# Mixture of experts: 64 full tiles and four of 64-row units in place of 71 tiles

### Which function is being tuned?

```python
logits = x_flat @ router_w + router_b
probs = softmax(logits)
top_w, top_idx = top_k(probs, 2)
comb = sum(top_w[..., None] * one_hot(top_idx, E), axis=1)
for e in range(8):
    h = gelu(x_flat @ expert_up[e].T)          # 256 -> 1024
    output += comb[:, e:e+1] * (h @ expert_down[e].T)   # 1024 -> 256
```

### What does the change do?

`NTILE` goes from 71 to 68. Tiles 56 to 59 (`PAIRS`) hold units of 64 rows, each of an expert of its own: two in the first three, one in the last. Each expert has its full tiles, and one unit for a remainder of up to 64 rows; the tables are made over 16 boundaries (8 experts' full tiles, 8 units) instead of 8. For a unit both products run on 64 moving columns with the expert's weights stationary; the second one so yields the result turned (width on partitions), in PSUM columns 0 to 255. ScalarE copies it to SBUF, TensorE transposes it two steps later, VectorE weighs it. A tile of two units is loaded with two transfers of 64 rows and scattered twice, with the rows of the other unit sent to dump rows.

```diff
-NTILE = 71
+NTILE = 68
+PAIRS = range(56, 60)
-XROWS = E * REG + (NTILE - TOK * 2 // 128) * 128
+XROWS = E * REG + 128
...
+        def turned(g):
+            return (g - LAG - 9) // 8 if g >= LAG and (g - LAG) % 8 == 1 else -1
+        def rows_of(j):
+            if j not in PAIRS:
+                return ((0, 0, 128),)
+            return ((0, 0, 64), (1, 64, 64)) if j < PAIRS[-1] else ((0, 0, 64),)
...
+                    for h, r0, nr in rows_of(j):
+                        n = 0
+                        for dk in range(2):
+                            for hw, hx in ((0, 0), (0, 1), (1, 0)):
+                                off = 512 * fm + 256 * dk + 128 * hw
+                                t = e.matmul(upb(j, k)[:, 128 * (fm % 4) + r0:128 * (fm % 4) + r0 + nr], WU[:, bass.ds(reg[j, h] * 4096 + off, 128)],
+                                             XTs[:, r, hx, dk, r0:r0 + nr], start=n == 0, stop=n == 5)
+                                n += 1
...
+                    else:
+                        for h, r0, nr in rows_of(i):
+                            for ob_c in range(2):
+                                n = 0
+                                for hw, hx in ((0, Hh), (0, Hl), (1, Hh)):
+                                    off = 512 * fk + 256 * hw + 128 * ob_c
+                                    t = e.matmul(yb[r][:, 128 * ob_c + r0:128 * ob_c + r0 + nr], WD[:, bass.ds(reg[i, 2 + h] * 4096 + off, 128)],
+                                                 hx[:, r, 128 * fk + r0:128 * fk + r0 + nr], start=(fk, h, ob_c, n) == (0, 0, 0, 0), stop=fk == 7 and n == 2,
+                                                 skip_group_check=True)
+                                    n += 1
...
+                i = turned(g)
+                if i in PAIRS:
+                    w.wait_ge(fy1.sem, fy1.at(i))
+                    for ob_c in range(2):
+                        t = e.transpose(yb[i % 2][:, 256 + 128 * ob_c:384 + 128 * ob_c], yt[:, i % 2, 128 * ob_c:128 * ob_c + 128], idf)
+                    t.then_inc(fyt.sem, 1)
...
+                link(e.tensor_tensor(te8, each_(bounds), groups, ALU.is_le))
+                link(e.tensor_reduce(TE[:, :], te8, AX.X, ALU.add))
...
+                link(e.tensor_tensor(te8, te8, each_(step), ALU.mult))
+                link(e.tensor_reduce(RB[:, :], te8, AX.X, ALU.add))
...
+                    e.tensor_scalar(Yf[:, i % NY, :], yb[i % 2][:, 256:512], ix[:, i % NX, 1:2], None, ALU.mult).then_inc(fy.sem, 1)
...
+                        e.activation(yt[:, r, :], yb[r][:, 0:256], ACT.Copy).then_inc(fy1.sem, 1)
...
+                    for h, r0, nr in rows_of(i):
+                        if h:
+                            w.wait_ge(l_y[i % NY], y_at(i) - 16)
+                        e.indirect_dma_start(
+                            out=out, out_offset=bass.IndirectOffsetOnAxis(ap=row_nos(i, h), axis=0), in_=Yf[:, i % NY, :], in_offset=None,
+                            bounds_check=TOK + 127, oob_is_err=True, compute_op=ALU.add).then_inc(l_y[i % NY], 16)
...
+            for p in (0, 64):
+                row = e.value_load(RBi[p:p + 1, j - EARLY:j - EARLY + 1], min_val=0, max_val=XROWS - 128)
+                e.dma_start(XS[p:p + 64, j % NX, :], xs[bass.ds(row, 64), :]).then_inc(l_xs[j % NX], 16)
```

More of the change, by code:

```diff
@@ L30 @@
 ONES = float(np.array([0x3F803F80], np.uint32).view(np.float32)[0])
-C_ID, C_MASK, C_U, C_SEL, C_M0, C_M1, C_TOK, C_EK, C_J, C_DUMP, C_RB, C_S0, C_IN, C_DN, C_END = (
-    0, 128, 256, 384, 416, 417, 418, 450, 458, 529, 530, 538, 540, 544, 552)
+C_ID, C_MASK, C_U, C_SEL, C_M0, C_M1, C_TOK, C_EK, C_J, C_DUMP, C_RB, C_S0, C_IN, C_DN, C_POS, C_STEP, C_SIDE, C_END = (
+    0, 128, 256, 384, 416, 417, 418, 450, 458, 474, 475, 483, 485, 489, 497, 549, 565, 566)
 class Signal:
@@ L352, in build @@
         RB = sb("RB", [128, NF], F32)
-        t8 = sb("t8", [128, 8, E], F32)
-        t8i = sb("t8i", [128, E], I32)
+        t8 = sb("t8", [128, 15, E], F32)
+        t8i = sb("t8i", [128, 2, E], I32)
+        TX = sb("TX", [128, 2, NF], F32)
+        PI = sb("PI", [128, len(PAIRS), 2], I32)
         cni = sb("cni", [128, E], I32)
-        te8 = sb("te8", [128, 67, E], F32)[:, 0:NF, :]
-        spare = sb("spare", [128, 168], F32)
+        spare = sb("spare", [128, 528], F32)
         WD = sb("WD", [128, E * 4096], BF)
@@ L370, in build @@
         SD = sb("SD", [128, 3, 4, 256], F32, cb)
+        te8 = SD[:, 2, :, :].rearrange("p a c -> p (a c)")[:, 0:NF * 2 * E].rearrange("p (j c) -> p j c", c=2 * E)
         cb.close()
@@ L524, in build @@
         parts = 8 * NTILE + LAG
+        fyt = sig("fyt", [(j,) for j in PAIRS])
+        def turned(g):
+            return (g - LAG - 9) // 8 if g >= LAG and (g - LAG) % 8 == 1 else -1
         within = len(of(bsteps, "moe")) - 1
+        def rows_of(j):
+            if j not in PAIRS:
+                return ((0, 0, 128),)
+            return ((0, 0, 64), (1, 64, 64)) if j < PAIRS[-1] else ((0, 0, 64),)
         def upb(j, k):
@@ L537, in xs_at @@
         def xs_at(j):
-            return 16 * (j // NX + 1)
+            return 16 * (j // NX + 1) + (16 if j >= PAIRS[0] and j % NX <= PAIRS[-1] % NX else 0)
         def y_at(j):
-            return 16 * (j // NY + 1)
+            return 16 * sum(len(rows_of(i)) for i in range(j % NY, j + 1, NY))
         ZS, ZD = pairs[0], pairs[1]
@@ L929, in load8 @@
                 e.reg_load(own, TEie[0:1, j:j + n] if j < EARLY else TEi[0:1, j - EARLY:j - EARLY + n])
-                return {j + k: e.snap(own[k], min_val=0, max_val=7) for k in range(n)}
+                found = {(j + k, 0): e.snap(own[k], min_val=0, max_val=7) for k in range(n)}
+                if j == PAIRS[0]:
+                    n = len(PAIRS)
+                    own_b = hands[(j + 8) % 16:(j + 8) % 16 + n]
+                    e.reg_load(own_b, TEi[64:65, j - EARLY:j - EARLY + n])
+                    found.update({(j + k, 1): e.snap(own_b[k], min_val=0, max_val=7) for k in range(n)})
+                    found.update({(j + k, 2 + h): e.snap(o[k], min_val=0, max_val=7) for h, o in enumerate((own, own_b)) for k in range(n)})
+                return found
             def part(g):
@@ L964, in part @@
                     hsl = slice(128 * fk, 128 * fk + 128)
-                    e.matmul(yb[r][:, 0:512], Hh[:, r, hsl], WD[:, bass.ds(reg[i] * 4096 + 512 * fk, 512)], start=fk == 0, stop=False,
-                             skip_group_check=True)
-                    t = e.matmul(yb[r][:, 0:256], Hl[:, r, hsl], WD[:, bass.ds(reg[i] * 4096 + 512 * fk, 256)], start=False, stop=fk == 7,
+                    if i not in PAIRS:
+                        e.matmul(yb[r][:, 0:512], Hh[:, r, hsl], WD[:, bass.ds(reg[i, 0] * 4096 + 512 * fk, 512)], start=fk == 0, stop=False,
                                  skip_group_check=True)
+                        t = e.matmul(yb[r][:, 0:256], Hl[:, r, hsl], WD[:, bass.ds(reg[i, 0] * 4096 + 512 * fk, 256)], start=False, stop=fk == 7,
+                                     skip_group_check=True)
[7 more added lines that the diff above has]
+                                                 hx[:, r, 128 * fk + r0:128 * fk + r0 + nr], start=(fk, h, ob_c, n) == (0, 0, 0, 0), stop=fk == 7 and n == 2,
+                                                 skip_group_check=True)
+                                    n += 1
                     if fk == 7:
                         t.then_inc(fdn.sem, 1)
+                i = turned(g)
[4 more added lines that the diff above has]
+                    t.then_inc(fyt.sem, 1)
                 if fm == KF1 and j + 1 < NTILE:
@@ L1260, in vector_tables, with each_ @@
         def vector_tables(e, w, link, n):
+            flat = t8[:, :, :].rearrange("p k c -> p (k c)")
+            early, sizes, ends, bounds, nxt, held, step = (flat[:, 8 * a:8 * b] for a, b in ((1, 2), (2, 4), (4, 6), (6, 8), (8, 10), (10, 12), (12, 14)))
+            pairs_end, first_row = flat[:, 112:113], flat[:, 113:114]
+            place_ = CF[:, C_POS:C_POS + NF]
+            groups = place_.rearrange("p (j a) -> p j a", a=1).broadcast_to([128, NF, 2 * E])
+            def each_(v):
+                return v.rearrange("p (a c) -> p a c", a=1).broadcast_to([128, NF, 2 * E])
@@ L1262, in vector_tables @@
             if n == 0:
                 e.tensor_copy(cni[:, :], CNT).then_inc(t_ci, 1)
[L1264 to L1269, removed]
@@ L1270, in vector_tables @@
-                link(e.tensor_tensor(t8[:, 2, :], t8[:, 2, :], t8[:, 5, :], ALU.subtract))
-                e.scalar_tensor_tensor(t8[:, 6, 0:7], t8[:, 5, 1:8], 128.0, t8[:, 6, 0:7], ALU.mult, ALU.add)
-            elif n == 1:
[L1273 to L1279, removed]
-            else:
-                link(e.tensor_tensor(te8[:, :, :], te8[:, :, :], over(t8[:, 3, :], NF), ALU.mult))
+                e.tensor_copy(early[:, 0:1], PMe[:, 0:1])
@@ new lines, in vector_tables @@
```

(77 more changed lines are left out.)

### What did one profiled run look like?

One profiled execution on the slowest core, in us unless ns is written; L12 is line 12 of the kernel. 1 busy time (PEld: TensorE's weight loads), 2 busy tenths in 40 slices (PEclk: granted clock), 3 DMA queues, 4 the chain that ended last, 5 costly groups with the idle time before them and its releaser, 6 DMA issues.

```text
span 1012.6 us, 31655 instructions
## 1 busy us (share of the span) xinstructions
PE 899.2 (89%) x11877; PEld 667.7 (66%) x11966; DVE 614.3 (61%) x1340; ACT 484.3 (48%) x810; POOL 527.2 (52%) x660
## 2 busy tenths in 40 slices
PE   4898898989897778989889888899999999999995
PEld 3566666666665545666556676687877878787783
DVE  4766676776676435676777765655555555555553
ACT  3556666766565445545554554233333333333331
POOL 2545655664655334457787876643434343444342
PEclk8999999999997878778897899999999999999998
DMA  9112333244234644345554433343333333333322
GB/s 288 47 38 59 83 110 103 75 92 128 75 83 124 139 153 138 100 126 167 166 168 136 129 89 81 81 91 49 50 48 50 49 49 49 51 51 49 51 32 24
DMA packets 133198, 92.97 MB, mean 92 GB/s; under 512 B 75712, under 2 KB 114112, under 8 KB 132928
## 3 DMA queue, kind: packets, MB, share of 16 engines
q1 hardware_dynamic: 119760, 73.10, 26.6%
q0 software_dynamic: 13296, 17.83, 10.4%
HBM read 54.65 MB, written 37.32 MB: 91 GB/s over the span
## 4 chain that ended last, share of the span: by engine, by line
PE 60%; DVE 11%; ACT 8%; DMA 6%; issue 5%; POOL 3%; SPq 3%; another core or an unknown queue 0%; DVEq 0%; POOLq 0%; ACTq 0%
PE pair L951 18%; PE pair L965 9%; PE pair L967 7%; PE pair L680 3%; PE pair L666 3%; PE pair L822 3%; PE pair L644 3%; DMA o_scr<-On 2%; DMA STG<-wup_in 2%; PE pair L836 2%; PE pair L693 2%; DVE SD L1147 2%; POOL sm L1571 1%; PE pair L917 1%; PE pair L840 1%
## 5 line engine op out<-in xcount | busy, mean ns | idle before, releaser
L951 PE MATMUL pair<-XTs,WU 128*128 128x128 bf16 x3408 | 285.3, 220 | 12.5 <-issue 6.2
L951 PEld LDWEIGHTS pair<-XTs,WU 128*128 x3408 | 238.7, 98 | 81.3 <-issue 18.3
L1608 POOL DMA_INDIRECT out_d<-XB x71 | 115.2, 1622 | 210.3 <-DVE XB L1313 190.9
L1484 ACT ACTIVATE Hf<-pair 128x512 f32<-128x512 f32 x142 | 84.9, 598 | 223.1 <-PE pair L951 209.0
L965 PE MATMUL pair<-WD,Hh 128*128 x479 | 181.1, 379 | 0.0
L1304 DVE CAST Hh<-Hf 128x512 bf16<-128x512 f32 x142 | 64.1, 451 | 171.6 <-ACT Hf L1484 163.1
L967 PE MATMUL pair<-WD,Hl 128*128 x568 | 154.7, 272 | 5.1 <-issue 0.2
L1529 POOL TENSOR_SCALAR_AFFINE_SELECT PT<-PT 128x512 f32<-128x512 f32 (+1 forms) x96 | 74.7, 792 | 63.2 <-ACT PT L1342 57.0
L1306 DVE TENSOR_TENSOR Hl<-Hf,Hh 128x512 bf16<-128x512 f32 x142 | 99.7, 702 | 4.9
L1037 DVE TENSOR_REDUCE mxn<-pair 128x4 f32<-128x1024 f32 x64 | 75.2, 1216 | 27.5 <-PE pair L625 27.5
L1147 DVE TENSOR_TENSOR SD<-pair,SD 128x1024 f32<-128x1024 f32 x48 | 58.7, 1222 | 51.3 <-ACT SD L1426 29.8
(11 more groups left out here) (241 smaller groups left out, 1826.0 us busy)
## 6 DMA issues: line engine op xcount, KB each, us to landing
XB<-xs_scr SPq DMA_DIRECT2D x71, 130.0 KB
STG<-wup_in SPq DMA_DIRECT2D x32, 256.0 KB, 5.0
q_scr<-SPL SPq DMA_DIRECT2D x16, 512.0 KB, 3.9
STG<-wdn_in SPq DMA_DIRECT2D x32, 256.0 KB, 2.8
o_scr<-On SPq DMA_DIRECT2D x32, 128.0 KB, 4.1
Mm<-o_scr SPq DMA_DIRECT2D x16, 256.0 KB, 3.0
CnT<-ctxt_in SPq DMA_DIRECT2D x16, 256.0 KB, 4.7
CX<-ctx_in SPq DMA_DIRECT2D x16, 256.0 KB
```

The source lines that it names most:

```text
L951: t = e.matmul(upb(j, k)[:, 128 * (fm % 4):128 * (fm % 4) + 128], WU[:, bass.ds(reg[j] * 4096 + off, 128)], XTs[:, r, hx, dk, :], start=n ...
L1484: e.activation(Hf[:, r, hs], upb(j, k), ACT.Gelu).then_inc(gel.sem, 1)
L1608: e.indirect_dma_start(out=out, out_offset=bass.IndirectOffsetOnAxis(ap=XS[:, i % NX, 256:257].bitcast(I32), axis=0), in_=Yf[:, i % NY, :] ...
```

### How long did it take before?

| | us |
|---|---|
| median of three runs | 1011.04 (1009.83 to 1020.5) |
| the profiled execution | 1014.33, span 1012.6 |
| TensorE matmuls busy | 899.2 (89%) |
| VectorE busy | 614.3 (61%) |
| GpSimd busy | 527.2 (52%) |
| ScalarE busy | 484.3 (48%) |

### What happened to the run time?

New time over old: 1.0247, so slower.

The changed kernel takes 1037.72 us, median of ten runs (1034.56 to 1042.54), against 1012.21 for the kernel before in its ten; the ratio is 1.0247 with a 95% interval from 1.022 to 1.0275. It is 2.5% slower. The profiled execution took 1036.9 us, its span is 1035.1.

The account below looks back on a forecast made before the run. TensorE was taken to set the pace over the last 370 us, with scatters binding the very end. Its 14 us gain, less 2 us for tables and some 3 for scatters, made net 9: 1002 us, 8 times in 10 between 996 and 1010.

Parts of the forecast that it names:

- The full tiles that go out: TensorE in the experts' part: seven full tiles taken out, at 5.53 us each, save 38.7 us.
- The matmuls of the units: TensorE in the four unit tiles: 32 ns a matmul, 24.6 us in sum with transposes, so TensorE gains 14 us.
- The tables: VectorE ahead of the hidden values: four wide passes grow from 440 to 832 elements, about 0.5 us each, 2 us.
- The scatters: Unit tiles: seven in a row at 4.57 us, 32 us against 24.6; queue falls 7 us behind, some 3 us stay.
- The way to the other side: Unit tiles: 64-column matmuls with loads take no less than 128-column ones, 1015 us; slower by over 1% had chance 0.10.

### Why was the prediction wrong?

The prediction was 1002 us, 9 us faster, in a range from 996 to 1010; measured were 1037.7, 25.5 us slower than the kernel before.

In what follows a unit is 64 rows of one expert. A step is an eighth of a tile on TensorE: the matmuls of the first product of one tile and of the second product of the tile ahead of it. A scatter is the indirect DMA that adds a tile's result to the output.

**The cause.** TensorE's queue computes each weight address that depends on the expert with a register instruction of its own, and in the units these came mostly 124 ns apart. Seven full tiles have 7 x 8 x 5 = 280 of them, the seven units 7 x 8 x 8 = 448. The trace of the kernel before has them too, of two kinds, one for each product:

```profile
L951 PEldq FUSED_REGOPS  x2272: 46/46/51, 584.3 to 996.6; - x190
L965 PEldq ALU_OP  x568: 32/32/42, 591.3 to 999.8; - x190
```

A FUSED_REGOPS is followed by the next register instruction after 124 ns there, an ALU_OP after 112 to 113. So in a full tile the five computations of a step need an estimated 4 x 124 + 113 = 609 ns of its 660 ns and hide behind matmuls of 128, 256 and 512 columns; in a step on two units sixteen take 2.0 us, and nothing hides them. The main cause is shown from both sides: with constant weight addresses in the unit tiles (those of one expert, so the choice of the expert is left out), and the same number of matmuls, loads and columns, a step fell from 2.08 to 0.70 us and the kernel from 1037.7 to 1008.0 us; with 192 more address computations in eight full tiles of the kernel before, and no change of the products, it rose from 1011.4 to 1037.35 us.

**The full tiles that go out** were forecast at 5.53 us each, 38.7 us, from the time between two scatters. That held: in every run the usual time between scatters of full tiles was 5.50 us, and the mean over tiles 20 to 53 was 5.6, by which seven are 39.2 us.

**The matmuls of the units** were forecast at 32 ns each, 24.6 us for all units with their transposes, so that TensorE would gain 14 us. The 32 ns came from a row of 16-column matmuls with a 128x128 weight load each. This is the step that failed. That row has no register instruction, as its weights lie at constant addresses, and the units' lie at computed ones; the computing of the addresses was put at nothing. With it a matmul took 87 ns. The array needs no more than was forecast: with constant addresses it was 29 ns, and TensorE then gained 14.8 us. Both are counted to TensorE's last matmul from the scatter of tile 53, the third tile ahead of the units: 90.2 us before, 75.4 with constant addresses, and 112.2 in the changed kernel, a loss of 22 us. From a gain of 14 to a loss of 22 are 36 us, as much as the whole miss.

The Trainium skill, in "TensorE: Matmul & The Clock Gate", section "Back-to-back issue gap", puts the isolated space between matmuls, with no budget for weight loads, at the columns divided by 2.4 plus 2.5 ns at the full clock, by which 64 columns make 29 ns, an estimate from that page. The run with constant addresses agrees, with 29 ns, though each of its matmuls has a load; the changed kernel's 87 ns don't come from that gap. The same section of the Trainium skill has about 81 ns a matmul for a stream of loads and 128-column matmuls. The full tiles' steps here differ, with 56 ns from one start to the next ((0.50 us - 219 ns) / 5 in a group of six, each with its load), and the measurement decides.

**The tables**, which VectorE makes ahead of the hidden values, were forecast at 2 us more. The three scatters next to them took 2.3 us longer with the wide tables, in each of four traces. That this reaches the end is not shown: up to the scatter of tile 53 two traces with the narrow tables differ by 2.7 us between them, and one of them is no faster there than the traces with the wide ones.

**The scatters** were forecast to fall 7 us behind, at 4.57 us each, and to leave 3 us at the end. In the changed kernel they left nothing: the products were so slow that only a short queue formed at the end of the unit tiles, which was gone three tiles later, and from TensorE's last matmul to the end it is 11.6 us, as before. Where the matmuls were fast, with constant addresses, the scatters did queue and 7.3 us of the gain were lost behind the last matmul; in a row they came 4.9 us apart on average. So the mechanism was right, its size over twice as large as forecast, and it was hidden here by the greater loss.

**The way to the other side** that was named, narrow matmuls with their loads as slow as 128-column ones, had the right sign, and the wrong mechanism and size: it put 1015 us. The range of the forecast stopped at 1010 us, and slower by over 1% had a chance of 0.10. Loads did hide behind 64 columns, at 29 ns, and 128 columns instead of 64 in the unit tiles left the time where it was (1034.4 us). The limit lay in the instruction stream ahead of the array.

**The half clock**, which the prediction didn't speak of, is no rival. The granted clock fell from 1.00 to 0.50 (2.4 to 1.2 GHz) within the unit tiles, and as many matmuls started in 4 us after it (47 to 49) as ahead of it (46 to 48). With 128 columns instead of 64 the clock stayed at 1.00 in these tiles, and TensorE's last matmul still came 112.1 us behind the scatter of tile 53.

### What carries over to other kernels?

Before matmuls are cut into narrower ones, count what each brings in the instruction stream: a price from a row holds only for the same kind of address, and an operand at a computed address brings an instruction that busy time and idle time don't show. Compare the starts of matmuls with the view of their line, which counts these instructions. A step whose computations are just hidden (an estimated 609 of 660 ns here) has no room for three more.

### What was not expected of the hardware?

The kernel before stands an estimated 50 ns a step from the limit by addresses: 192 more register instructions in it cost 26 us. And the granted clock fell to 0.50 some 16 us into the unit tiles, with 64-column matmuls about 85 ns apart, and stayed at 1.00 in these tiles both with 128 columns at that pace and with 64 columns at 29 ns.
